# The values of the last cross-attention phase formed in the recurrence and in the opening of the ternary stage

**Trace summary.** How to read it: one execution, slowest core, us unless ns; L and a number is a source line. 1 busy time by engine, 2 the same in 40 slices (tenths; PEclk the granted TensorE clock), 3 DMA queues, 4 the chain that set the end, 5 groups by cost and what they waited for, 6 DMA issues and landing times. The chain is left out here.

```text
span 998.3 us, 21878 instructions
## 1 busy us (share of the span) xinstructions
PE 899.3 (90%) x6841; PEld 770.6 (77%) x6841; DVE 830.8 (83%) x2052; ACT 716.6 (72%) x2335; POOL 555.9 (56%) x803
## 2 busy tenths in 40 slices
PE   4653777969999999999999999999999999997878
PEld 3542554458899989999999888888899999996647
DVE  8997887979988889888888999998877777776860
ACT  3769976958888877888887787787666666664303
POOL 1000002047887767778876778887766666664115
PEclk9966999989999999999999999999999999999879
DMA  9100004330000100001011111111100000000500
GB/s 335 48 1 0 1 1 148 144 120 2 2 20 25 44 23 1 2 2 43 2 44 54 37 35 33 44 39 35 36 12 12 11 12 17 12 2 1 175 22 22
DMA packets 32289, 40.44 MB, mean 41 GB/s; under 512 B 2416, under 2 KB 24752, under 8 KB 31920
## 3 DMA queue, kind: packets, MB, share of 16 engines
q1 hardware_dynamic: 31792, 38.00, 11.6%
q0 software_dynamic: 384, 1.05, 0.3%
HBM read 32.22 MB, written 6.82 MB: 39 GB/s over the span
## 5 line engine op out<-in xcount | busy, mean ns | idle before, releaser
L1627 ACT ACTIVATE a_p<-a_kT_sc_ps,a_nmax 128x64 f32<-128x64 f32 x512 | 154.2, 313 | 73.6 <-DVE a_nmax L1489 71.2
L1456 POOL TENSOR_TENSOR a_cat<-a_tb,a_mb 128x512 fp32r<-128x512 bf16 x128 | 148.3, 1158 | 94.0 <-DVE a_tb L1508 83.7
L1438 POOL TENSOR_TENSOR a_r<-a_v,a_minus_half 128x6 f32<-128x6 f32 x128 | 172.8, 1350 | 17.9 <-DVE a_v L1484 16.8
L1484 DVE TENSOR_REDUCE a_v<-a_sq 128x6 f32<-128x774 f32 x128 | 122.4, 956 | 54.5 <-ACT a_sq L1646 53.7
L1722 PE MATMUL a_pj_ps<-wp,a_cat 128*128 128x256 f32 x1024 | 154.8, 294 | 5.9 <-POOL a_cat L1456 5.6
L1686 PE MATMUL a_qo_ps<-wq,a_xqf 128*128 128x512 f32 x512 | 151.1, 417 | 0.0
L1722 PEld LDWEIGHTS a_pj_ps<-wp,a_cat 128*128 128x128 f32 x1024 | 128.8, 189 | 23.2 <-POOL a_cat L1456 9.6
L1780 PE MATMUL a_kT_sc_ps<-a_kT,a_qT 128*128 128x64 f32 x1024 | 128.6, 269 | 0.0
L1780 PEld LDWEIGHTS a_kT_sc_ps<-a_kT,a_qT 128*128 128x128 f32 x1024 | 124.4, 192 | 0.3 <-issue 0.3
L1443 POOL TENSOR_TENSOR a_pn<-a_p,a_rsum 128x256 f32<-128x256 f32 x128 | 79.0, 617 | 78.8 <-DVE a_rsum L1583 78.0
L1530 DVE TENSOR_TENSOR a_yb<-a_qo_ps,a_ism 128x512 bf16<-128x512 f32 x128 | 88.4, 691 | 26.8 <-PE a_qo_ps L1710 25.5
(11 more groups left out here) (337 smaller groups left out, 2004.1 us busy)
## 6 DMA issues: line engine op xcount, KB each, us to landing
w_work<-in_wprojT SPq DMA_DIRECT2D x4, 1024.0 KB, 6.9
values_ahead<-lq_vals SPq DMA_DIRECT2D x16, 256.0 KB, 2.0
a_ctx<-in_ctxT SPq DMA_DIRECT2D x32, 128.0 KB, 2.2
a_v<-values_ahead SPq DMA_DIRECT2D x32, 128.0 KB, 2.2
x_res<-in_x SPq DMA_DIRECT2D x4, 512.0 KB, 5.7
vT<-in_ctxT SPq DMA_DIRECT2D x2, 1024.0 KB, 9.9
w_work<-in_wqT SPq DMA_DIRECT2D x2, 1024.0 KB, 8.1
lq_ctx<-in_ctxT SPq DMA_DIRECT2D x4, 512.0 KB, 7.6
```

The source lines that it names most:

```text
L1438: nc.gpsimd.tensor_tensor(r6[:], v6[:], minus_half[:], ALU.pow).then_inc(r_ready, 1)
L1456: nc.gpsimd.tensor_tensor(cat[out8.n % 2][:], tb[:], mb[:], ALU.subtract).then_inc(cat_ready, 1)
L1484: nc.vector.tensor_reduce(v6[:], sq[:], AX.X, ALU.add).then_inc(sums_ready, 1)
L1627: nc.scalar.activation(pe_s[:, a * S:(a + 1) * S], sc_ps[:, a * S:(a + 1) * S], ACT.Exp, bias=nmax[:, a:a + 1], accum_out=psum_s[:, a:a + ...
```

**Timings so far.**

| | before |
|---|---|
| time, median of 3 runs | 1000.91 us |
| the profiled execution, its own time | 1000.15 us |
| its span | 998.3 us |
| TensorE (PE) matmuls, busy | 899.3 us (90%), 6841 |
| VectorE (DVE) busy | 830.8 us (83%) |
| ScalarE (ACT) busy | 716.6 us (72%) |
| GpSimd (POOL) busy | 555.9 us (56%) |

**Computes.**

```python
x = x + wkv(w, u, layernorm(x), ctx)              # recurrence over the 64 steps, ctx as its v
x = x + ternary_ffn(layernorm(x), w1, w2, w3)     # hidden 704
x = x + xattn(layernorm(x), ctx, ...)             # below
x = x + routed_ffn(layernorm(x), ...)             # 8 experts, top 2

def xattn(h, cond, ...):                          # 16 query heads, 8 key/value heads, d = 128
    ...
    core = _gqa(q, k, v)                          # q, k, v from h: phases 0 and 1
    qx = _ln(_fp8_linear_pertensor(ln_out, wqx, ...))
    kvx = jnp.einsum('bsi,oi->bso', cond, w_kv_x)  # from cond alone, fp32
    kx, vx = jnp.split(kvx, 2, axis=-1)
    kx = _ln(kx.reshape(b, sc, g, d), kxln_w, kxln_b)
    xout = _gqa(qx, kx, vx)                        # phases 2 and 3
    return quantised(concat([core, xout])) @ wproj.T
```

**Change tried.** The values of phase 3 are formed ahead too, 16 tiles of 128 tokens, in plain fp32: tiles 0 to 11 in the recurrence stage (three after the exponents of the second group, four after those of the fourth, five after the last sums), each copied out of PSUM by ScalarE into one of seven slots in a room of `xq8` and stored to DRAM; tiles 12 to 15 at the opening of the ternary stage, before TensorE's first step, with three copies by VectorE and one by ScalarE. The value weights and the last four tiles of `ctx` are loaded for it. In attention, phase 3 then loads its values as phase 2 does: its value matmuls, its value copies and the four value pieces of its weights are gone. Cut to its core:

```diff
-def wkv_stage(k, x, ctxT, params, ternary_w, aw, source):
+WKV_VALUES = 12
+def wkv_stage(k, x, ctxT, params, ternary_w, aw, source, lv):
...
+        wv = sb("wkv_wv", [P, KC, KVC])
...
+        v_banks = [den_ps[0], den_ps[1], num_ps[0], e_ps[0], r_ps[0], e_ps[1], r_ps[1],
+                   den_ps[0], den_ps[1], num_ps[0], num_ps[1], den_ps[0]]
...
+                sp.dma_start(wv[:], lv["w"]).then_inc(wv_in, 16)
                 load_ternary_weights(sp, k["tw"], *ternary_w)
                 load_weights(sp, aw, first_views(aw), source, "qkvp")
+                for i in range(WKV_VALUES):
+                    sp.wait_ge(v_taken, i + 1)
+                    sp.dma_start(lv["dram"][i], lv["room"][i % len(lv["room"])]).then_inc(lv["out"], 16)
...
+                def take_values(first, last):
+                    for i in range(first, last):
+                        act.wait_ge(v_done, i + 1)
+                        slots = len(lv["room"])
+                        if i >= slots:
+                            act.wait_ge(lv["out"], 16 * slots)
+                        nc.scalar.activation(lv["room"][i % slots], v_banks[i][:], ACT.Copy).then_inc(v_taken, 1)
...
                     exps(2 * g + 1)
+                    if g == 1:
+                        take_values(0, 3)
+                    if g == 3:
+                        take_values(3, 5)
                     if g >= 2:
                         first_heads_act(act, nc, aw, 9 * (g - 2), 9 * (g - 1))
+                    if g == 3:
+                        take_values(5, 7)
                     guess_rcp(g - 1)
...
                 first_heads_act(act, nc, aw, 18, N_HEADS)
+                take_values(7, WKV_VALUES)
...
                     if m >= PAIRS - GT // 2:
-                        pe.wait_ge(E_ready, 2 * NG)
-                        pe.wait_ge(R_ready, 2 * NG)
+                        pe.wait_ge(v_taken, 7)
                     elif m >= 2:
                         pe.wait_ge(y_ready, m - 1)
+                    else:
+                        pe.wait_ge(v_taken, 3)
...
+                def values_of(first, last):
+                    for i in range(first, last):
...
+                        elif 3 <= i < 7:
+                            pe.wait_ge((E_ready, R_ready)[(i - 3) % 2], 2 * NG - 1 + (i - 3) // 2)
+                        elif 7 <= i < 11:
+                            pe.wait_ge(y_ready, PAIRS - GT // 2 - 1 + (i == 10))
+                        elif i == 11:
+                            pe.wait_ge(v_taken, 8)
+                        for h in range(KC):
+                            done = nc.tensor.matmul(
+                                v_banks[i][:], vT[:, h].rearrange("p b s -> p (b s)")[:, i * P:(i + 1) * P],
+                                wv[:, h, :], start=(h == 0), stop=(h == KC - 1))
+                        done.then_inc(v_done, 1)
...
                     exponents(2 * g + 1)
+                    if g == 1:
+                        values_of(0, 3)
+                    if g == 3:
+                        values_of(3, 7)
...
                     sums(m)
+                values_of(7, WKV_VALUES)
...
-def ternary_ffn_stage(k, aw):
+def ternary_ffn_stage(k, aw, ctxT, lv):
...
+                sp.dma_start(wv[:], lv["w"]).then_inc(wv_in, 16)
+                sp.dma_start(ctx[:], ctxT[:, WKV_VALUES * P:].rearrange("(h p) t -> p h t", p=P)).then_inc(wv_in, 16)
...
                 chain.settle()
+                for i in range(N_VALUES - 1):
+                    dve.wait_ge(v_done, i + 1)
+                    nc.vector.tensor_copy(vals[i][:], v_banks[i][:]).then_inc(v_dve, 1)
...
                 quantised(Tile(0))
+                act.wait_ge(v_done, N_VALUES)
+                nc.scalar.activation(vals[N_VALUES - 1][:], v_banks[N_VALUES - 1][:], ACT.Copy).then_inc(v_act, 1)
...
+                pe.wait_ge(wv_in, 32)
+                for i in range(N_VALUES):
+                    for h in range(KC):
+                        done = nc.tensor.matmul(v_banks[i][:], ctx[:, h, i * P:(i + 1) * P], wv[:, h, :],
+                                                start=(h == 0), stop=(h == KC - 1))
+                    done.then_inc(v_done, 1)
...
                             pe.wait_ge(w_ready, 4)
+                            pe.wait_ge(v_dve, N_VALUES - 1)
+                            pe.wait_ge(v_act, 1)
...
-            if u.phase + 1 == AHEAD_PHASE and m < V_PIECES:
+            if u.phase + 1 >= AHEAD_PHASE and m < V_PIECES:
...
-                        if u.phase != AHEAD_PHASE:
+                        if u.phase < AHEAD_PHASE:
                             wait_unit(act, pv_done, u.before(4))
                             nc.scalar.activation(v_s[u.n % 4][:], kv_bank(u)[:, KW:2 * KW], ACT.Copy
...
-                            for c, w in ((0, wk), (KW, wv))[:1 if u.phase == AHEAD_PHASE else 2]:
+                            for c, w in ((0, wk), (KW, wv))[:1 if u.phase >= AHEAD_PHASE else 2]:
```

More of the change, by code:

```diff
@@ L138, in build_program @@
             aw = attention_weights(tok, held, work)
-            values = nc.dram_tensor("values_ahead", (NT, P, KVC), F32).ap()
+            values = nc.dram_tensor("values_ahead", (N_PHASES - AHEAD_PHASE, NT, P, KVC), F32).ap()
             sources = phase_sources(wqT, wkT, wvT, wqxT, wkvxT, wprojT)
             stage = tok["stage_sem"] = StageSems(nc)
-            wkv_stage(tok, x, ctxT, params, (w1T, w3T, w2T), aw, sources[0])
+            values_room = xq8[:].rearrange("p a t -> p (a t)").bitcast(F32)[:, 2 * KC * HID + HC * C:]
+            last_values = dict(room=[values_room[:, i * KVC:(i + 1) * KVC] for i in range(7)], out=sem("values_out"),
+                               dram=values[N_PHASES - 1 - AHEAD_PHASE], w=sources[N_PHASES - 1]["v"])
+            wkv_stage(tok, x, ctxT, params, (w1T, w3T, w2T), aw, sources[0], last_values)
             aw["sets"] = [weight_set(tok, held, 0)]
             stage = tok["stage_sem"] = stage.follow()
-            ternary_ffn_stage(tok, aw)
+            ternary_ffn_stage(tok, aw, ctxT, last_values)
             stage = tok["stage_sem"] = stage.follow()
-            ln_quant_stage(tok, xq8, aw, sources, ctxT, values)
+            ln_quant_stage(tok, xq8, aw, sources, ctxT, values[0])
             stage.follow()
@@ L283, in sums_in @@
             return (e_ps if last else den_ps)[m % 2], (r_ps if last else num_ps)[m % 2]
+        v_banks = [den_ps[0], den_ps[1], num_ps[0], e_ps[0], r_ps[0], e_ps[1], r_ps[1],
+                   den_ps[0], den_ps[1], num_ps[0], num_ps[1], den_ps[0]]
+        wv_in, v_done, v_taken = sem("wkv_wv_in"), sem("wkv_v_done"), sem("wkv_v_taken")
         x_in = [sem(f"x_in{i}") for i in range(4)]
@@ L524, in sums @@
                         last.then_inc(ready, 1)
+                def values_of(first, last):
+                    for i in range(first, last):
+                        if i == 0:
+                            pe.wait_ge(wv_in, 16)
+                            for h in range(KC):
+                                pe.wait_ge(v_in[h], 16)
+                        elif 3 <= i < 7:
[9 more added lines that the diff above has]
+                        done.then_inc(v_done, 1)
                 pe.wait_ge(consts, 4)
@@ L700, in pieces_until @@
 def pieces_until(phase, m=0):
-    return N_PIECES * (phase - 1) + m - (V_PIECES if (phase, m) >= (AHEAD_PHASE, V_PIECES) else 0)
+    skipped = sum((phase, m) >= (ahead, V_PIECES) for ahead in range(AHEAD_PHASE, N_PHASES))
+    return N_PIECES * (phase - 1) + m - V_PIECES * skipped
 class Piece:
@@ L772, in ternary_ffn_stage @@
         gam = [sb(f"tf_gam{i}", [P, 1]) for i in range(4)]
+        N_VALUES = NT - WKV_VALUES
+        ctx = sb("tf_ctx", [P, KC, N_VALUES * P])
+        wv = sb("tf_wv", [P, KC, KVC])
+        vals = [sb(f"tf_vals{i}", [P, KVC]) for i in range(N_VALUES)]
+        wv_in, v_done = sem("tf_wv_in"), sem("tf_v_done")
+        v_dve, v_act = sem("tf_v_dve"), sem("tf_v_act")
         xT_ps = psum("tf_xT_ps", [P, BANK])
@@ L777, in ternary_ffn_stage @@
         y_ps = psum("tf_y_ps", [P, BANK])
+        v_banks = [*h1_ps, *h3_ps]
         consts_ready, wsum_ready, w_ready = sem("tf_consts_ready"), sem("wsum_ready"), sem("tf_w_ready")
@@ L790, in _ @@
             @block.sync
-            def _(sp):                sem.clear_spent(sp)
+            def _(sp):
+                sem.clear_spent(sp)
+                sp.dma_start(wv[:], lv["w"]).then_inc(wv_in, 16)
+                sp.dma_start(ctx[:], ctxT[:, WKV_VALUES * P:].rearrange("(h p) t -> p h t", p=P)).then_inc(wv_in, 16)
+                for i in range(N_VALUES):
+                    if i < N_VALUES - 1:
+                        sp.wait_ge(v_dve, i + 1)
+                    else:
+                        sp.wait_ge(v_act, 1)
+                    sp.dma_start(lv["dram"][WKV_VALUES + i], vals[i][:]).then_inc(lv["out"], 16)
+                sp.wait_ge(lv["out"], 16 * NT)
             @block.gpsimd
@@ L1357, in copied_values @@
         def copied_values(u):
```

(23 more changed lines are left out.)

**Forecast.** The prediction took TensorE to bound attention's last phase: about 22 us from 32 shorter units and perhaps 1 us from weight pieces, against 4 us of early forming. 1000.9 - 23 + 4 gave about 982 us, range 975 to 991.

**Outcome.** The edit saved 1.7% of the run time.

| | before | after |
|---|---|---|
| time, median of 10 runs each | 1000.90 us | 981.69 us |
| ratio, 95% interval | | 0.983 (0.9789 to 0.9871) |
| the profiled execution, its own time | 1000.15 us | 979.40 us |
| its span | 998.3 us | 977.6 us |
| PE busy, matmuls | 899.3 us, 6841 | 899.4 us, 6713 |

The change makes the kernel faster, by 19.2 us in the medians and 20.7 us between the two profiled spans; whether by 2% or a little less, the interval leaves open. Some executions of the kernels before and after and of two of the four experiments are 11 to 15 us longer than the rest; medians, ratios and intervals include them. The profiled execution of the kernel after is 2.3 us faster than its median, so what its trace shows of the cost may be the low end.

The account below looks back on a forecast made before the run.

Parts of the forecast that it names:

- TensorE sets the last phase, and a freed unit is again set by TensorE: Attention's last phase: TensorE busy all 100 us from 760 to 860 us, and still full in units without value matmuls.
- the way to the other side: Strongest contrary case, 1004 us: late tiles at half clock, late loads, ScalarE's copies holding the recurrence, VectorE pacing freed units.
- VectorE setting the freed units: Attention's last phase, part of the contrary 1004 us: VectorE, 77 us busy of 100, rather than TensorE paces units.
- A unit falls from 5.84 to 5.14 us, about 22 us in 32 units: Attention's last phase: six value matmuls fewer per unit, 32 x (5.84 - 5.14), a gain of about 22 us.
- ScalarE's copy is off the path: Attention's last phase: removing ScalarE's value copy, 392 ns a unit, was taken to add nothing to the gain.
- Four weight pieces fewer give about 1 us: Attention's phase before the last: four value weight pieces no longer split, a gain of perhaps 1 us.
- The five late tiles end the recurrence 3 us later: Recurrence's end: five value tiles start after TensorE's sums at 65.4 us, need about 9 us, cost 3 us.
- these tiles run at half clock: Recurrence's end, part of the contrary 1004 us: the five late value tiles run at half clock.
- The opening tiles reach 1 to 2 us past the wait: Ternary opening: four value tiles need 7 us or more plus two loads, outlasting TensorE's 14.4 us wait by 1 to 2 us.

**Why the prediction was right, and where its terms were off.**

The kernel went from 1000.9 to 981.69 us; 982 us was forecast, from a gain of 23 us and a cost of 4. Main cause: six matmuls in each of 32 units were taken out of the last attention phase, which TensorE sets, and put where TensorE mostly waited. With those matmuls alone put back into the changed kernel, the time is 1002.69 us and a unit (half of a tile of 128 tokens) again 5.86 us, as before; with them gone it is 5.22 us. With the early forming left out and the freed attention kept, four executions took 978.05, 979.68, 991.83 and 992.02 us; the longest, whose profile was kept, lost its time in the routed stage, as its attention ended 1.85 us ahead of the changed kernel's. With the early forming alone the time is 1002.73 us.

- *TensorE sets the last phase, and a freed unit is again set by TensorE.* Right before the change, and for three freed units in four: PE is busy 93.80 of 93.80 us over sixteen units before and 83.41 of 83.60 after. In every fourth unit VectorE, with two extra operations of 0.74 us on `x_res`, delays the scores' maxima, ScalarE's exponentials behind them and with these PE's transposes of the key: 5.46 us instead of 5.14. This reading of the rows was not tested by a run. It is a small part of what one strand of the way to the other side, VectorE setting the freed units, had meant.
- *A unit falls from 5.84 to 5.14 us, about 22 us in 32 units.* The step is sound, the term too large: it is 5.86 to 5.22 us, 0.64 instead of 0.70, or 20.5 us. The six matmuls took 0.72 us of PE's stream, and 5.86 - 0.72 = 5.14 us is what three units in four now take; the fourth takes 5.46 us. The 5.14 us of the prediction had come from 36 us near the end of the phase before (690 to 726 us) with 294 matmuls, taken as 42 a unit and so as 7.0 units. That reading was wrong, since the stretch held value matmuls of two units of the last phase:

```profile
719.54 0.88 PE L1750 MATMUL a_kv_ps<-wv,a_ctxp 128*128 128x256 f32 x6
...
725.40 0.88 PE L1750 MATMUL a_kv_ps<-wv,a_ctxp 128*128 128x256 f32 x6
```

So it counted too many units; and VectorE still split weight pieces until 705 us, where none was thought to be left. The key products in it start at 692.61, 697.75, 703.41, 708.55, 713.69 and 718.83 us: 5.24 us a unit, with a long unit there too.
- *ScalarE's copy is off the path.* Right: with the copy still gone but the matmuls back, a unit takes 5.86 us as before.
- *Four weight pieces fewer give about 1 us.* Right: 0.9 us in the first units that used to split them.
- *The five late tiles end the recurrence 3 us later.* Right, 3.30 us: VectorE waits 3.54 us for the block to close. That these tiles run at half clock, another strand of the way to the other side, did not happen: the clock was 0.59 from 60 to 65 us, under the sums, and 1.00 from 65 to 75 us, under the tiles.
- *The opening tiles reach 1 to 2 us past the wait.* Too much: they end at 89.83 us, and what TensorE needs next comes at 90.21. They delay nothing there.
- *What was not seen:* these tiles leave TensorE at its higher clock for the first ternary steps (1.00 instead of 0.71 from 86 to 97 us), worth 1.41 us; with the four tiles left out, these steps again took 7.81 us instead of 6.40. So the cost up to attention is 1.9 us in the changed kernel's profile; with the same early stages and the old attention it is 3.5 us, near the 4 that were forecast, as the clock came back later in the quantisation stage.

That the number came out within 0.3 us is partly chance. The units gave 1.9 us less than forecast, but 1.1 us that nobody had forecast came where the last phase begins and ends, so that the gain was 22.5 us instead of 23; and the cost was 1.9 to 3.5 us instead of 4.

**What to carry to other kernels.**

Work that depends on nothing computed late is worth moving out of a stage that its engine sets, even at a higher price where it lands (fp32 here, 1.72 us a tile of 128 tokens from start to start, against 1.44 us in two units of attention), as long as it lands in that engine's waits. Price the freed unit over a whole period of the stage (four units here) by two marks of one engine, not by instructions counted in a short window, which may hold parts of another phase. Of the places to move to, the end of a block is the dear one: seven tiles in the recurrence's gaps and four at the ternary opening delayed nothing in the trace, but the five behind the recurrence's last sums held every engine for 3.3 us.

**What the runs showed of the hardware.**

Filling a wait of TensorE can pay twice. Before, TensorE stood still for 5.9 us at 43 us, had a granted clock of 0.51 from 50 to 55 us, and its transposes came 0.21 us apart; with four value tiles in that gap the clock was 1.00 and the same transposes came 0.11 us apart, though there it bought nothing, as VectorE set the pace. At the ternary opening the same effect bought 1.41 us. The Trainium skill, page "TensorE: Matmul & The Clock Gate", section "HAM oscillation — how this bites in real kernels", says that long waits of TensorE send it back to its low clock, so that the next burst starts slow; both of these places agree with it (0.51 behind the wait of 5.9 us, 0.50 from 85 to 90 us at the end of one of 14.4 us).

Around the end of the ternary stage the clock fell without such a wait. From 155 to 160 us TensorE was busy 2.67, 2.67 and 2.42 us, with no pause over 1.5 us, in the changed kernel, in the one with the early forming alone and in the one with the six matmuls put back; in the next 5 us they were granted 0.69, 0.50 and 0.50. The kernel before and the one with the freed attention alone kept 1.00 there, at 2.52 and 2.67 us of work. What tells these apart stays open. In the routed stage the profiled run with the freed attention alone was granted 0.50 from 910 to 930 us, where the changed kernel had 0.98; with the same matmuls in that stage, it took 90.6 instead of 76.1 us from its last `a_cat` to its end. Why its clock was low there was not tried.
